# A fused attention and expert kernel: 66-row natural scores, expert rounds of four blocks with row halves, and another order at both ends of attention

### What does this kernel compute?

```python
def _fff(x, node_w, node_b, w1, b1, w2, b2):
    cur = jnp.zeros((N,), jnp.int32)
    for _ in range(DEPTH):                     # 4 levels, 16 leaves
        score = jnp.einsum('nd,nd->n', xf, node_w[cur]) + node_b[cur]
        cur = 2 * cur + 1 + (score >= 0).astype(jnp.int32)
    sel = jax.nn.one_hot(cur - N_NODES, N_LEAVES)
    hidden = jax.nn.relu(jnp.einsum('nd,ldh->lnh', xf, w1) + b1[:, None, :]) * sel.T[:, :, None]
    return jnp.einsum('lnh,lho->no', hidden, w2) + sel @ b2
...
x = x + xattn(layernorm(x), ctx, ctx, w_q, w_k, w_v, w_o)   # 16 sequences of 256 rows, 16 heads of 16, causal
z = layernorm(x)
q, k, v = (_fff(z, *tree) for tree in trees)                # three trees, hidden width 64, output 256
x = x + softmax(q k^T / 16) v                               # per sequence, one head
```

### Which lines change?

- The natural scores use all 66 stacked rows. The two extra rows of q are set to zero by one more small store for each group of four heads, after the transposed scores have used them.
- Near the end of attention, the loads of the second and third tree's weights are issued later, the third's in two halves, the page zeroing and the scatters in another order; the maxima of the last sequence are transposed earlier.
- Small bf16 products whose result is not used (`warm`) are put at several places at the end of attention and ahead of the expert rounds, and more of them in the front; the front stacks its first sequence in another order.
- An expert round takes four pages. Pages are paired so that one has its hidden rows on partitions 0 to 63 and the other on 64 to 127; the output product has 64 rows, and the bias is a product of its own, a one-hot column per page against hi and lo bias rows of all leaves. Each page's weight copy is split in two. Loops are unrolled, and xb is loaded two rounds further ahead.

```diff
 def scores(b, n, u, j):
-    pe.wait_ge(stacked[j // 2][1 - u], 16 * STACKS * (n + 1 + u))
+    pe.wait_ge(stacked[j // 2][1 - u], 16 * ((STACKS + 1) * (n + 1 + u) - 1))
...
-    mm(ps[:, 0:S], q[0:KS, t, P:S], k[0:KS, t, :], start=True, stop=False)
-    mm(ps[:, S:S + P], q[0:KS, t, 0:P], k[0:KS, t, 0:P], start=False, stop=False)
+    mm(ps[:, 0:S], q[0:KM, t, P:S], k[0:KM, t, :], start=True, stop=False)
+    mm(ps[:, S:S + P], q[0:KM, t, 0:P], k[0:KM, t, 0:P], start=False, stop=False)
 def stack(b, s, r, ms=(0, 1)):
...
+    if 0 in ms and b >= 2:
+        sp.dma_start(q4[s][KS:KM, hs, :].bitcast(FP), zero[0:KM - KS, 0:S].unsqueeze(1).to_broadcast([KM - KS, 4, S])
+                     ).then_inc(stacked[r][s], 16)
 def load_table(t, k):
...
-    sp.dma_start(wl[t][0:HID + 1, ls, W2:WROW], leafw2[t, :, ls, :]).then_inc(wt_late[t], 16)
-    sp.dma_start(wl[t][HID + 1:P, ls, W2:WROW],
-                 zero[HID + 1:P, 0:WROW - W2].unsqueeze(1).to_broadcast([P - HID - 1, LEAVES // PIECES, WROW - W2])
-                 ).then_inc(wt_late[t], 16)
+    for half in (0, HID):
+        sp.dma_start(wl[t][half:half + HID, ls, W2:WROW], leafw2[t, 0:HID, ls, :]).then_inc(wt_late[t], 16)
 def step(b, n, u):                       # SyncE
-    if b == NB - 1:
-        sp.wait_ge(xn_done, T * NB)
-        sp.wait_ge(v_ps, NB)
-        for k in range(PIECES):
-            load_table(1, k)
-    if b == NB:
-        sp.wait_ge(st_ps, PAIRS * (NB - 1))
-        for k in range(PIECES):
-            load_table(2, k)
     if b == NB - 1:
         sp.wait_ge(ml_sb, b + 1)
         sp.wait_ge(st_ps, PAIRS * (b - 1))
         sp.dma_start(q4[u][KS + 1:KS + 2, :, :].bitcast(FP), m_lo[:].bitcast(FP)).then_inc(m_row, 16)
...
+    if b == NB - 1:                      # last in the step
+        sp.wait_ge(xn_done, T * NB)
+        sp.wait_ge(v_ps, NB)
+        for k in range(PIECES):
+            load_table(1, k)
...
+    if b in (NB, NB + 1):
+        sp.wait_ge(st_ps, PAIRS * (NB - 1))
+        half = PIECES // 2
+        for k in range((b - NB) * half, (b - NB + 1) * half):
+            load_table(2, k)
 # TensorE
-    WARM, FILL = 36, 6
+    WARM, FILL, FILL_K, FILL_X = 36, 6, 24, 8
+    IDLE = 14, 24, 30, 8, 16, 70, 80
...
+    if j == 0 and b == NB - 1:
+        maxima_T(b, u)                   # ahead of scores_T
...
-    for e in range(2):
-        last = mm(banks[4 + u % 2][:, e * D:e * D + D], hT[u % 2][e][:], wb[u % UP][:, e, W2:W2 + D],
-                  start=True, stop=True)
+    for r in range(2):
+        for e in range(2):
+            half = slice(e * HID, (e + 1) * HID)
+            mm(pairs[2 + q % 2][:, e, r * D:r * D + D], hT[q % 2][half, r, :],
+               wb2[(2 * q + r) % UP][half, 0:D], start=True, stop=False)
+        for e in range(2):
+            half, page = slice(e * HID, (e + 1) * HID), 4 * q + 2 * e + r
+            last = mm(pairs[2 + q % 2][:, e, r * D:r * D + D], sel[half, page:page + 1].to_broadcast([HID, P]),
+                      b2t[half, q // QUADB, :], start=False, stop=True)
 # VectorE
 def take_weights(tree, i, u):
-    leaf = v.value_load(blockleaf[0:1, bass.ds(2 * g + e, 1)], min_val=0, max_val=LEAVES - 1)
-    nc.vector.tensor_copy(wb[u % UP][:, e, :], wl[tree][:, bass.ds(leaf, 1), :].rearrange("p o n -> p (o n)"))
+    leaf = v.value_load(blockleaf[0:1, bass.ds(2 * XB * i + page, 1)], min_val=0, max_val=LEAVES - 1)
+    here = wl[tree][:, bass.ds(leaf, 1), :].rearrange("p o n -> p (o n)")
+    nc.vector.tensor_copy(wb1[u % UP][:, e, :], here[:, 0:W2]).then_inc(w_cp, 1)
+    nc.vector.tensor_copy(wb2[u % UP][half, :], here[half, W2:WROW]).then_inc(w_cp, 1)
 # ScalarE
-    nc.scalar.activation(hT[u % 2][e][0:HID, :], banks[2 + u % 2][hs, 0:P], ACT.Relu,
-                         bias=wb[u % UP][0:HID, e, B1:B1 + 1]).then_inc(h_sb, 1)
+    nc.scalar.activation(hT[q % 2][:, r, :], banks[2 + q % 2][:, r * P:r * P + P], ACT.Relu,
+                         bias=wb2[(2 * q + r) % UP][:, D:D + 1]).then_inc(h_sb, 1)
```

More of the change, by code:

```diff
@@ L57 @@
 QB = XB // 2
+AHEAD = 2
 PAIRB = BLOCKS // 2
@@ L89, in build @@
         onesb = sb("onesb", [P, P], BF)
-        xn2s = [sb(f"xn2s{i}", [P, T, D]) for i in range(RING)]
+        b2t = sb("b2t", [P, TREES, D], FR)
+        sel = sb("sel", [P, TREES * BLOCKS], FR)
+        pmod_i, pmod = sb("pmod_i", [P, 1], I32), sb("pmod", [P, 1])
         zero = sb("zero", [P, 3 * D])
@@ L150, in build @@
         oh = [at(f"oh{i}", [P, T * TREES * LEAVES], BF) for i in range(2)]
+        xn2s = [at(f"xn2s{i}", [P, T, D]) for i in range(RING)]
+        b2raw = at("b2raw", [P, TREES, D])
         scope.close()
@@ L156, in build @@
                          for t in range(2)]
-        wb = [sb(f"wb{i}", [P, 2, WROW]) for i in range(UP)]
+        wb1 = [sb(f"wb1{i}", [P, 2, W2]) for i in range(UP)]
+        wb2 = [sb(f"wb2{i}", [P, WROW - W2]) for i in range(UP)]
         xb = [sb(f"xb{i}", [P, 4, D]) for i in range(QB)]
-        xbT = [sb(f"xbT{i}", [P, C, 2, P]) for i in range(2)]
-        hT = [[sb(f"hT{i}_{e}", [P, P]) for e in range(2)] for i in range(2)]
+        xbT = [sb(f"xbT{i}", [P, C, 4, P]) for i in range(2)]
+        hT = [sb(f"hT{i}", [P, 2, P]) for i in range(2)]
         yb = [sb(f"yb{i}", [P, 4, D]) for i in range(QB)]
@@ L204, in build @@
         scat = [sems(f"scat{t}_", RING) for t in range(TREES)]
-        (xbT_ps, xbT_sb, h_ps, h_sb, y_ps, y_sb, w_cp, hT_one, hT_pad) = (
-            sem(n) for n in "xbT_ps xbT_sb h_ps h_sb y_ps y_sb w_cp hT_one hT_pad".split())
+        (xbT_ps, xbT_sb, h_ps, h_sb, y_ps, y_sb, w_cp, b2_zero, b2_in, b2_hi, b2_lo, b2_sb, pmod_sb, sel_sb2) = (
+            sem(n) for n in ("xbT_ps xbT_sb h_ps h_sb y_ps y_sb w_cp b2_zero b2_in b2_hi b2_lo b2_sb pmod_sb "
+                             "sel_sb2").split())
         xb_in, y_out = sems("xb_in", QB), sems("y_out", QB)
+        xb_first = sem("xb_first")
         q_in, k_in = sem("q_in"), sem("k_in")
@@ L285, in load_xr, with landed @@
                 sp.dma_start(xr[s][:], x[bass.ds(b * S, S), :].rearrange("(t p) d -> p t d", p=P)).then_inc(xr_in[s], 16)
+            def landed(n):
+                return 16 * ((STACKS + 1) * n - 1) if n > 0 else 0
             def unload(b, n, s, m):
@@ L333, in first_weights @@
                 sp.dma_start(wl0[:, ls, 0:W2], leafw1[0, :, ls, :]).then_inc(wt_late[0], 16)
+                for half in (0, HID):
+                    sp.dma_start(wl0[half:half + HID, ls, W2:WROW], leafw2[0, 0:HID, ls, :]).then_inc(wt_late[0], 16)
                 if k == 0:
-                    sp.wait_ge(w_pad, 1)
-                sp.dma_start(wl0[0:HID + 1, ls, W2:WROW], leafw2[0, :, ls, :]).then_inc(wt_late[0], 16)
+                    sp.wait_ge(b2_zero, 1)
+                    for row in range(0, P, 32):
+                        sp.dma_start(b2raw[row:row + LEAVES, :, :],
+                                     leafw2[:, HID, :, 0:D].rearrange("t l d -> l t d")).then_inc(b2_in, 16)
             def step(b, n, u):
-                if b == NB - 1:
-                    sp.wait_ge(xn_done, T * NB)
-                    sp.wait_ge(v_ps, NB)
-                    for k in range(PIECES):
-                        load_table(1, k)
-                if b == NB:
-                    sp.wait_ge(st_ps, PAIRS * (NB - 1))
-                    for k in range(PIECES):
-                        load_table(2, k)
                 if b == NB - 1:
@@ L362, in step @@
                     unload(b + 2, n + 1, u, 0)
-                zero_pages(b)
+                if b < NB:
+                    zero_pages(b)
+                if b == NB - 1:
+                    sp.wait_ge(zeroed[0], 16 * TREES * (b // 2 - 1))
+                    zero_pages(b + 1)
                 if has(b, -1):
@@ L383, in step @@
                     first_weights(b - 4)
+                if b == NB - 1:
+                    sp.wait_ge(xn_done, T * NB)
+                    sp.wait_ge(v_ps, NB)
+                    for k in range(PIECES):
+                        load_table(1, k)
+                    for later in (b + 2, b + 3):
+                        sp.wait_ge(zeroed[later % 2], 16 * TREES * (later // 2 - 2))
+                        zero_pages(later)
+                if b in (NB, NB + 1):
[3 more added lines that the diff above has]
+                        load_table(2, k)
             def ramp():
@@ L392, in ramp @@
                 sp.wait_ge(unloaded[0], 16 * KP)
-                for r in range(2):
+                for r in range(4):
                     stack(0, 0, r, ms=(1,))
                 unload(0, 0, 0, 0)
+                sp.wait_ge(unloaded[0], UNLOADS)
+                for r in range(2):
+                    stack(0, 0, r, ms=(0,))
                 unload(1, 0, 1, 1)
                 for r in range(2, 4):
-                    stack(0, 0, r, ms=(1,))
-                sp.wait_ge(unloaded[0], UNLOADS)
-                for r in range(4):
                     stack(0, 0, r, ms=(0,))
@@ L426, in load_quad @@
```

(210 more changed lines are left out.)

36 lines of the change are left out of this document (15 added, 21 removed).

### What did one profiled run look like?

How to read it: one execution, slowest core, us unless ns; L and a number is a source line. 1 busy time by engine, 2 the same in 40 slices (tenths; PEclk the granted TensorE clock), 3 DMA queues, 4 the chain that set the end, 5 groups by cost and what they waited for, 6 DMA issues and landing times.

```text
span 725.5 us, 15706 instructions
## 1 busy us (share of the span) xinstructions
PE 665.4 (92%) x5069; PEld 531.7 (73%) x5069; DVE 437.4 (60%) x1359; ACT 332.2 (46%) x625; POOL 330.0 (45%) x528
## 2 busy tenths in 40 slices
PE   7689999999999999999999948359999999979997
PEld 6467878887887888788877837337777777668995
DVE  2344566887888789788877626733333333236664
ACT  1103544444444444444443324038888888723332
POOL 5503332456546655655565353630017647633441
PEclk9858999999999999999998869569999999989999
DMA  6977776878788787978876699447779989845553
GB/s 193 249 232 245 243 233 182 277 246 264 224 277 280 229 256 262 279 214 273 261 234 183 183 254 268 161 174 262 257 247 337 342 321 342 290 138 165 166 165 101
DMA packets 103372, 172.47 MB, mean 238 GB/s; under 512 B 13816, under 2 KB 71688, under 8 KB 103304
## 3 DMA queue, kind: packets, MB, share of 16 engines
q1 hardware_dynamic: 91448, 144.80, 63.6%
q0 software_dynamic: 9216, 25.18, 10.2%
q10 hardware_dynamic: 2640, 1.65, 0.8%
HBM read 89.28 MB, written 79.69 MB: 233 GB/s over the span
## 4 chain that ended last, share of the span: by engine, by line
PE 85%; DMA 5%; DVE 4%; SPq 3%; issue 1%; ACT 1%; POOL 1%; DVEq 0%; ACTq 0%; POOLq 0%
PE banks L780 10%; PE banks L486 8%; PE banks L498 8%; PE banks L543 6%; PE banks L771 6%; PE banks L502 5%; PE banks L518 5%; PE banks L760 4%; PE banks L825 4%; PE banks L658 4%; PE banks L630 4%; PE banks L846 3%; PE banks L814 2%; PE banks L499 2%; PE banks L519 2%; PE banks L648 2%
## 5 line engine op out<-in xcount | busy, mean ns | idle before, releaser
L1426 POOL TENSOR_SCALAR_AFFINE_SELECT pt<-pt 128x256 f32<-128x256 f32 x240 | 93.5, 413 | 181.8 <-ACT pt L877 181.3
L877 ACT ACTIVATE pt<-banks 128x768 f32<-128x768 f32 x128 | 103.7, 811 | 153.6 <-PE banks L519 137.4
L1119 DVE TENSOR_REDUCE mneg<-banks 128x2 f32<-128x512 f32 x240 | 121.9, 549 | 70.6 <-PE banks L502 69.8
L1439 POOL DMA_INDIRECT xs_dram<-xn2s,place x96 | 95.9, 999 | 41.9 <-issue 23.1
L780 PE MATMUL banks<-wb,hT 128*128 128x256 f32 x288 | 81.2, 405 | 0.0
L498 PE MATMUL banks<-k,q 64*128 64x256 f32 x240 | 74.9, 362 | 5.3 <-DVE mneg L1119 4.0
L1310 DVE COPY wb<-tables 128x385 f32 x96 | 36.7, 382 | 64.2 <-issue 43.8
L518 PE MATMUL banks<-q,k 66*128 66x256 f32 x240 | 72.9, 354 | 0.9 <-ACT pt L877 0.9
L498 PEld LDWEIGHTS banks<-k,q 64*128 64x128 f32 x240 | 45.1, 188 | 27.4 <-issue 21.9
L1496 POOL DMA_INDIRECT q_all<-ys_dram,place x32 | 31.3, 979 | 72.3 <-PE banks L780 63.3
L780 PEld LDWEIGHTS banks<-wb,hT 128*128 128x128 f32 x288 | 48.8, 189 | 16.1 <-issue 12.2
(11 more groups left out here) (179 smaller groups left out, 1342.7 us busy)
## 6 DMA issues: line engine op xcount, KB each, us to landing
xb<-xs_dram SPq DMA_DIRECT2D x36, 512.0 KB, 5.5
ys_dram<-yb SPq DMA_DIRECT2D x36, 512.0 KB, 3.9
k<-parts_dram SPq DMA_DIRECT2D x128, 128.0 KB, 2.9
q<-parts_dram SPq DMA_DIRECT2D x128, 128.0 KB, 3.6
xs_dram<-zero SPq DMA_DIRECT2D x45, 256.0 KB, 4.2
parts_dram<-q_hi SPq DMA_DIRECT2D x32, 256.0 KB
xs_dram<-zero SPq DMA_DIRECT2D x18, 384.0 KB, 4.6
xt<-x SPq DMA_DIRECT2D x16, 256.0 KB, 4.7
```

Of the source, the lines that this page charges most:

```text
L877: nc.scalar.activation(pt[:, 2 * p:2 * p + 2, :], st_banks(b, p)[:, :, 0:S + P], ACT.Exp, scale=SC).then_inc(exp_sb, 1)
L1119: last = nc.vector.tensor_reduce(mneg[1 - u][:, t, 2 * j:2 * j + 2], S_BANKS[:, :, cols], axis=AX.X, op=ALU.max, negate=True)
L1426: last = pool.affine_select(out=dg, in_=dg, compare_op=ALU.is_ge, fill=0.0, base=0, pattern=[[0, 2], [1, P]], channel_multiplier=-1)
L1439: gp.indirect_dma_start(xs_dram[tree], bass.IndirectOffsetOnAxis(ap=place[:, k:k + 1], axis=0), xn2s[m % RING][:, t, :], None).then_inc(sc ...
```

### What were the times without the change?

| what | us |
|---|---|
| time before, median of 3 (lowest, highest) | 726.28 (722.63, 726.91) |
| the profiled execution's own time | 727.2 |
| its span | 725.5 |

### Did it help?

Run time went up by 20.9%.

| | us |
|---|---|
| before, median of 10 (lowest, highest) | 727.4 (722.63, 731.71) |
| after, median of 10 (lowest, highest) | 887.54 (871.72, 895.09) |
| ratio after to before, 95% interval | 1.209 (1.2005 to 1.2174) |
| the profiled execution of after, its span | 886.34, 884.6 |

The account below looks back on a forecast made before the run. The prediction took TensorE to bound attention, an idle gap behind queued transfers its end, and VectorE's copies the expert rounds. 726 less 11 (attention), 16 (its end), 3 (filler products) and 14 (rounds) gave 682 us, range 664 to 704.

Parts of the forecast that it names:

- The step that failed: Expert rounds: weight copies at 0.38 us plus 0.45 issue put VectorE at some 3.7 us per four pages; counted 14 us less.
- TensorE's 3.2 us: Expert rounds: overlapping row halves and single-pass bias give 3.2 us for four blocks instead of 4.16, 34 us over 36 rounds.
- its main risk: Expert rounds: if row halves do not overlap, a round needs 4.6 us, 16 us more in all.
- Attention, forecast at 11 us less: Attention, about 60 to 400 us: 66-row products shorten gaps by 12 to 23 us; VectorE and extra stores keep some, 11 counted.
- The end of attention, forecast at 16 us less: End of attention: tables' transfers after the last row of maxima and an earlier transpose of the maxima remove 16 us.
- The unused products, forecast at 3 us: End of attention and front: filler products give perhaps 3 us by the clock, which is 0.50 from 460 to 480 us.

### Why was the prediction wrong?

**The main cause.** The change makes a round of four pages but leaves the ring of weight buffers, which VectorE fills, at four pairs of pages, so it holds two rounds instead of four. VectorE may refill it only once the outputs of two rounds back are done, and TensorE has nothing but transposes to do until the refill is complete. VectorE's four register reads and eight copies, about 5 us from the end of the outputs to the first products, stand on the path in all of the 36 rounds but the first two. With eight buffers in place of four, and all else as changed, the kernel took 722.7 us (median) instead of 887.5; the rounds fell from 8.71 to 4.37 us.

**What the 8.71 us of a round are made of.** 1.42 us are TensorE's clock: in the waits for the copies it idles, the granted clock goes between its two levels (1.2 and 2.4 GHz), 0.72 of full on the mean, and every product takes longer. With unused products in the waits the clock was 1.00 and a round took 7.29 us, 835.45 us in all. The next 2.92 us, down to 4.37, are the part of the wait that goes when the ring holds four rounds. The Trainium skill, "TensorE: Matmul & The Clock Gate", Part 1, says that the clock falls to half rate when TensorE has been idle; these traces agree (0.72 with the waits, 1.00 with the waits filled).

**The step that failed** is the one that priced the weight copies as VectorE's pace of some 3.7 us for four pages, to be compared with TensorE's 3.2 us, as if the two ran side by side. They ran one after the other, in rounds of 8.71 us. The changed code takes two buffers a round (`(2 * q + r) % UP`) and leaves `UP = 4`; the forecast did not ask how many rounds those buffers now are. The kernel before shows that a ring of two rounds is enough to cost much: with two buffers and no other change it took 804.79 us, against 726.14 with four.

**The pace itself was sized too low.** With eight buffers, where the two engines do run side by side, a round takes 4.37 us and not 3.7. VectorE makes two copies for each page (0.24 and 0.31 us) and stands 0.67 us on the mean ahead of them, reading the leaf's number (78.9 us in 118 such gaps from 480 to 620 us), where the forecast went by 0.38 for the copy and 0.45 ahead of it. The round is longer than the 4.14 us of two rounds before, so even the repaired order wins nothing in this stage. 722.7 against 726.14 us lies within the spread of either kernel's runs.

**Row halves do overlap.** The forecast counted on output products of 64 rows, two halves of TensorE at a time, and named as its main risk that the halves might not overlap. They do: with eight buffers and without the register reads (each page then takes a fixed leaf's weights) a round took 3.37 us against the 3.2 forecast and 4.14 for two rounds before, and the kernel 685.62 us. Four half-row output products with their bias products take 1.3 us there, where two whole-row rounds took 2 times 1.06. That the forecast of 682 us has the size of this kernel is luck: the real copies do not allow that gain. The loss came by a way that the prediction did not name. The Trainium skill, "TensorEngine Tiling (Array Packing)", Gotcha 1, says that row tiles that run at the same time write to different PSUM banks. The changed code does so (`pairs[2 + q % 2][:, e, ...]`); no run here puts both halves into one bank.

**Attention, forecast at 11 us less.** The forecast was that 66-row products everywhere take away the gap behind the natural scores. The gap fell from 0.15 to 0.06 us, and TensorE's busy time from 60 to 410 us from 348.5 to 328.7 us. But its waits in the same stretch rose from 2.2 to 21.4 us, 8.5 of them for the row maxima on VectorE and 12.9 for small transfers, so that in the profiled execution nothing was won. From the first to the last maxima it took 370.6 and 376.6 us in the two kernels with 64 rows, and 371.7, 365.2, 365.2, 363.8, 355.0 and 368.5 in the six with 66: 8.7 us less on the mean. As these six differ by up to 16.7 us among themselves, the size is not settled.

**The end of attention, forecast at 16 us less, gave about 3.** The forecast was that the last row of maxima no longer queues behind the weight tables' transfers. That wait went, but TensorE had stood still for it for 9.9 us before, less than the 16 counted. From the last maxima to the first copy of a round it takes 63.0 us on the mean of the six kernels with the new order, against 65.8 in the two with the old. The chain of after holds 8.5 us of scatters on GpSimd ahead of a variance and 4 us of bias preparation on VectorE where the gap was. No run moved these back, so that they are the whole of it is read from the chain, not shown. The unused products, forecast at 3 us, go with a clock of 0.83 from 460 to 480 us, where it was 0.50; no run shows what they are worth in time. In the front the maxima of the steady part start at 39.5 to 41.4 us in the six kernels, and at 44.8 and 41.3 in the two with the old front, which is not clear of the spread.

### What carries over to other kernels?

Count a ring of buffers in rounds, not in buffers: whoever doubles the work of a round halves the depth of every ring that keeps its size, and where the refill then waits for the last step before the one that needs it, the engine that refills is on the path in full. A comparison of engines' paces holds only when the order of waits lets them run side by side, so check for each pair what the slower one's first instruction waits for. Put register reads and address work that depend on no buffer ahead of the wait for it: that alone brought 887.5 us to 732.6 here, the return of the clock included.

### What did the runs show of the hardware?

- Work that yields nothing made the kernel faster by some 50 us: 50 products of 128 columns in each round's wait, 2.96 us, kept the granted clock at 1.00 instead of 0.72.
- A read of a number into a VectorE register kept the engine from its copies for 0.67 us on the mean and up to 2.3 us, between copies of 0.2 to 0.3 us. Four reads in a row gave the same round as four apart (4.39 against 4.37 us), and without them it took 3.37 us.
- Transfers moved 379 GB/s at a share of 1.00 without the reads, with TensorE busy throughout the same 60 us; 337 GB/s, at a share of 0.95, was the most in a stretch of the kernel before.
